# Attention and a dropping mixture of experts on one core: the output bank of the attention shared by two groups of heads

## The chip, the core and the metric

The kernel runs on one core of a Trainium2 chip. A core has a matrix engine (TensorE, PE in the rows), a vector engine (VectorE, DVE), a scalar engine (ScalarE, ACT), a general engine (GpSimd, POOL) and a queue engine that issues DMAs (SyncE, SP). They run side by side and meet only through semaphores. The metric is the time of one execution on the device in microseconds, the median of several runs.

## The reference

```python
x = L0_attn_x                                  # (4, 512, 128)
xn = layernorm(x)
# attention: 16 heads of 8 channels, causal
qk = xn @ qk_w + qk_b;  v = xn @ v_w
attn = softmax(causal(q @ k.T / sqrt(8)))
new_attn = resid_gain * attn + skip_gain * eye - centre_gain * uniform   # uniform: 1/row in the lower triangle
s = (new_attn @ v) @ cproj_w
# mixture of experts: 16 experts, top 1, capacity int(1.25 * 2048 / 16) = 160; what is over it is dropped
probs = softmax(xn @ gate_w.T);  expert = argmax(probs)
y[t] = probs[t, expert] * relu(xn[t] @ w1[expert]) @ w2[expert]          # 128 -> 512 -> 128
out = x + s * silu(y)
```

Everything is float32.

## The kernel before

There are B = 4 sequences of S = 512 tokens, and 4 groups of G = 4 heads in each, so K = 16 groups k. For each group the scores are computed twice. `scores_by_query` (L804, bank `s1_bank`) has queries on the partitions, and VectorE takes the row maxima of them (`row_maxima`, L1156). POOL splits the maxima into three bf16 parts (`split_maxima`, L557), TensorE transposes them (`turn_max`, L905), ScalarE copies and four DMAs put them into rows of the stack of keys and queries. `scores_by_key` (L834, `s2_bank`) then gives the scores less the maximum, keys on the partitions; ScalarE takes the exponential into `probs` (L685), POOL zeroes the future in the diagonal blocks (`mask_probs`, L546), and `weigh_values` (L869) multiplies with the values.

`v_aug` holds, per token and head, the 8 values and a 1, so that a product with it gives 8 sums and the softmax's denominator: 9 weight columns. The four heads of a group write to partitions 32j to 32j + 8 of the one bank `o_bank`, over the four blocks of keys kb. When a group is done, `copy_o` (L368) copies the bank to `oT_sb` (on ScalarE, in the last three stages on VectorE), `turn_o` (L887) turns it by four transposes into one of the two banks `mi_bank`, and `normalise` (L1170, VectorE) takes the reciprocal of the denominators (`rec`), multiplies by the gain (`recg`), applies it (`onorm`) and adds the result to `attn`. `attn` holds what skip and centre gains add (`prefix_values`, L526, POOL; `sum_values`, L894, TensorE; `take_off_means`, L1188, VectorE).

The order is written by hand (L61 to L153). Stage k of 5 turns holds the scores by key of group k, the scores by query of group k + 2, and the weighing, copy and transposes of group k - 1: weighing in turns 0 and 2, `copy_o` in turn 3, `oT` in turn 4. So the transposes of an even group stand in an odd stage, and the other way round. The experts fill stages 2 to 12: `hid` (two halves, hidden matmuls L926, ScalarE's relu L708), `res` (result L936, VectorE's copy L1238), and `resT`, which turns four blocks of results back to token rows (L914, VectorE's copy L1241) for a DMA to HBM. From stage 13 on POOL gathers the results per token (`gather`, L517) and multiplies them by their probability (`gate`, L573).

All these small products take the two `mi_bank` in turn. `uses` (L156) is the list of uses in the order of the program: use n has bank n % 2 and waits until use n - 2 is freed (`take`, L324). Every engine's order comes from the same table, so each executes its instructions in a fixed order.

At the start VectorE normalises the first sequence (L1061 writes `xn`), TensorE transposes it, and q and k are computed, split in three bf16 parts and placed in the stack by DMA. POOL meanwhile fills constants: part of the stack (L492), the ones in `v_aug` (L495), and some masks.

## Time and profile before

| what | value |
|---|---|
| runs (3) | 272.61, 272.63, 273.52 us; median 272.63 |
| the profiled execution | 272.06 us, of which the span from first to last instruction is 270.3 |
| PE busy | 215.1 us, 80% |
| DVE busy | 171.7 us, 64% |
| ACT busy | 136.2 us, 50% |
| POOL busy | 129.9 us, 48% |
| mean granted clock of TensorE | 0.872 of full speed |

Busy time says how long an engine had an instruction at work, and not that it set the end. The timeline gives each instruction's start and length in us from the start of the span, and in brackets how long its engine sat idle before it and which instruction of another engine ended that. Equal neighbours are merged (x4). The ends of matmuls are modelled, so neighbours overlap a little.

### The profile page before, as it was taken

The numbers are of one execution on the slowest core, as the hardware profiler recorded it, in microseconds if no ns is written. First come the engines' busy times: TensorE is split into PE (matmuls) and PEld (weight loads), VectorE is DVE, ScalarE is ACT, GpSimd is POOL, SyncE is SP. The second block draws the span as 40 slices with busy tenths as digits, with TensorE's granted clock in tenths as the row PEclk, the third lists the DMA queues.
The fourth block names the chain that finished last, engine by engine and source line by source line (L and its number), as shares of the span: only waits on it lengthen the run. The fifth ranks groups of instructions, "written<-read, shape, count | busy, mean of one in ns | idle before, by whom it ended". The sixth has DMA issues, their size and how long they took to land.

```text
span 270.3 us, 4766 instructions
## 1 busy us (share of the span) xinstructions
PE 215.1 (80%) x1631; PEld 115.5 (43%) x1631; DVE 171.7 (64%) x510; ACT 136.2 (50%) x278; POOL 129.9 (48%) x222
## 2 busy tenths in 40 slices
PE   5638479495679998999898899989998995896352
PEld 1326232131253654656464456455564641363022
DVE  6964979356318776786778676868867695112043
ACT  4521403263346776745565574556665656548110
POOL 7044417788264618632631344052413316788824
PEclk9975955579759999999999999999999999689655
DMA  6199501124900112195232406940510001111105
GB/s 187 28 217 257 171 2 49 42 89 135 257 19 2 49 34 80 25 231 178 78 83 79 119 2 152 237 122 4 156 43 2 2 3 49 41 40 41 27 0 155
DMA packets 29785, 23.58 MB, mean 87 GB/s; under 512 B 3121, under 2 KB 26050, under 8 KB 29762
## 3 DMA queue, kind: packets, MB, share of 16 engines
q1 hardware_dynamic: 28704, 21.20, 30.0%
q0 software_dynamic: 1024, 2.07, 2.7%
q8 instruction: 13, 0.21, 0.4%
q14 instruction: 10, 0.08, 0.1%
q10 hardware_dynamic: 34, 0.01, 0.0%
HBM read 12.09 MB, written 4.72 MB: 62 GB/s over the span
## 4 chain that ended last, share of the span: by engine, by line
PE 50%; DVE 18%; POOL 10%; issue 9%; DMA 7%; ACT 3%; SPq 1%; POOLq 0%; DVEq 0%; ACTq 0%
PE o_bank L881 10%; PE s_bank L854 8%; PE mi_bank L926 6%; DVE s_bank L1164 5%; PE mi_bank L936 5%; PE s_bank L817 5%; POOL xn L521 4%; PE mi_bank L751 3%; DMA slot_sb<-slot_rows 3%; PE s_bank L831 3%; POOL slot_rows L513 2%; DMA stack<-parts 2%; DVE mx L1168 2%; PE mi_bank L914 2%; POOL probs L554 2%
## 5 line engine op out<-in xcount | busy, mean ns | idle before, releaser
L685 ACT ACTIVATE probs<-s_bank 128x512 f32<-128x512 f32 x160 | 87.2, 600 | 49.1 <-PE s_bank L854 48.9
L1164 DVE CUSTOM_DVE_ANT_0 s_bank<-s_bank,causal 128x384 f32<-128x384 f32 (+1 forms) x128 | 78.0, 644 | 44.3 <-PE s_bank L817 43.2
L554 POOL TENSOR_SCALAR_AFFINE_SELECT probs<-probs 128x512 f32<-128x512 f32 x64 | 39.9, 636 | 88.1 <-ACT probs L685 88.0
L817 PE MATMUL s_bank<-stack 64*128 64x512 bf16 (+3 forms) x256 | 58.6, 326 | 6.2 <-DVE mx L1164 3.1
L854 PE MATMUL s_bank<-stack 64*128 64x128 bf16 (+3 forms) x256 | 49.3, 316 | 1.7 <-ACT probs L685 1.4
L881 PE MATMUL o_bank<-probs,v_aug 128*9 128x256 f32 (+3 forms) x512 | 44.3, 465 | 6.8 <-POOL probs L554 4.3
L1168 DVE TENSOR_REDUCE mx<-s_bank 128x2 f32<-128x512 f32 (+1 forms) x64 | 32.7, 553 | 0.6 <-PE s_bank L831 0.4
L926 PE MATMUL mi_bank<-slot_xT,w_sb 128*128 128x160 f32 x128 | 22.6, 311 | 7.2 <-DVE onorm L1181 2.8
L854 PEld LDWEIGHTS s_bank<-stack 64*128 64x128 bf16 x256 | 14.9, 96 | 31.4 <-ACT probs L685 18.3
L817 PEld LDWEIGHTS s_bank<-stack 64*128 64x128 bf16 x256 | 19.9, 96 | 19.0 <-DVE mx L1164 10.3
L881 PEld LDWEIGHTS o_bank<-probs,v_aug 128*9 128x9 f32 x512 | 11.3, 93 | 31.6 <-issue 25.8
L926 PEld LDWEIGHTS mi_bank<-slot_xT,w_sb 128*128 128x128 f32 x128 | 18.1, 190 | 9.9 <-DVE onorm L1181 3.5
L708 ACT ACTIVATE hid<-mi_bank 128x320 f32<-128x320 f32 x32 | 13.5, 448 | 16.4 <-PE mi_bank L926 16.3
L936 PE MATMUL mi_bank<-hid,w_sb 128*128 128x160 f32 x128 | 20.8, 306 | 1.0 <-DVE cum_part L1195 1.0
L513 POOL DMA_INDIRECT slot_rows<-xn,idx x16 | 15.8, 990 | 8.7 <-issue 4.3
L936 PEld LDWEIGHTS mi_bank<-hid,w_sb 128*128 128x128 f32 x128 | 17.8, 190 | 2.1 <-DVE cum_part L1195 1.7
L521 POOL DMA_INDIRECT xn<-result_rows,idx x16 | 16.4, 1024 | 4.4 <-issue 4.4
L1164 DVE DVE_READ_ACCUMULATOR2_ANT mx<- 128x1 f32 x128 | 18.0, 140 | 0.0
L365 DVE COPY oT_sb<-o_bank 128x512 f32<-128x512 f32 x3 | 2.1, 691 | 23.9 <-PE o_bank L881 23.9
L717 ACT ACTIVATE mx_rows<-mi_bank 48x128 bf16<-48x128 bf16 x16 | 4.3, 268 | 19.3 <-PE mi_bank L908 19.3
L831 PE MATMUL s_bank<-causal,identb 128*128 128x256 bf16 x64 | 13.5, 295 | 0.0
L891 PE MATMUL mi_bank<-identf,oT_sb 128*128 128x128 f32 x64 | 11.5, 309 | 1.1 <-DVE oT_sb L365 0.9
(132 smaller groups left out, 264.0 us busy)
## 6 DMA issues: line engine op xcount, KB each, us to landing
w_sb<-in_L_ffn_w SPq DMA_DIRECT2D x32, 256.0 KB, 3.3
stack<-parts SPq DMA_DIRECT2D x24, 256.0 KB, 4.3
slot_rows<-slot_sb SPq DMA_DIRECT2D x1, 1280.0 KB, 6.9
result_rows<-slot_sb SPq DMA_DIRECT2D x5, 256.0 KB, 2.4
x_sb<-in_L_attn_x SPq DMA_DIRECT2D x4, 256.0 KB, 4.1
stack<-mx_rows SPq DMA_DIRECT2D x64, 3.0 KB
out<-w_sb SPq DMA_DIRECT2D x3, 256.0 KB, 2.3
slot_rows<-xn,idx POOLq DMA_INDIRECT x16, 2.2
```

The source lines that it names most:

```text
L513: pool.indirect_dma_start(slot_rows, bass.IndirectOffsetOnAxis(ap=idx[:, t:t + 1].bitcast(U32), axis=0), xn[:, t, :], None, bounds_check=S ...
L521: pool.indirect_dma_start(fg[:, t, :], None, result_rows, bass.IndirectOffsetOnAxis(ap=idx[:, t:t + 1].bitcast(U32), axis=0), bounds_check ...
L554: nc.gpsimd.affine_select(out=v, in_=v, compare_op=ALU.is_ge, fill=0.0, base=0, pattern=[[0, G], [1, P]], channel_multiplier=-1).then_inc( ...
L685: nc.scalar.activation(probs[:, k % 2, S2_ITEMS[at], :], s2_bank[n % S2_BANKS][:, :], ACT.Exp, scale=SCALE).then_inc(s2_free, 1)
L817: mm = nc.tensor.matmul(pt[:, j * w:(j + 1) * w] if len(blocks) > 1 else pt[:, 0:w], stack[rows, b, g * GP + j, 0, qt * P:(qt + 1) * P], s ...
L831: nc.tensor.matmul(diag, identb[:, :], neg, start=False, stop=True, skip_group_check=True)\
L854: mm = nc.tensor.matmul(pt[:, at:at + w], stack[rows, b, g * GP + j, 1, kb * P:(kb + 1) * P], stack[rows, b, g * GP + j, 0, kb * P:S], sta ...
L881: mm = nc.tensor.matmul(o_bank[32 * j:32 * j + HD + 1, kb * P:S], v_aug[:, b * QT + kb, g * G + j, :], probs_of(k % 2, j, kb), start=(kb = ...
L926: mm = nc.tensor.matmul(m[:, j * CAP:(j + 1) * CAP], w1_sb[:, e % WR, at:at + P], slot_xT[:, e * CAP:(e + 1) * CAP], start=True, stop=True ...
L936: mm = nc.tensor.matmul(m[:, 0:CAP], w2_sb[:, e % WR, c, :], hid[:, e % 2, c, :], start=(c == 0), stop=(c == FC - 1))
L1164: nc.vector.tensor_tensor_reduce(bank, bank, causal[:, S - w:S], 1.0, NEG, ALU.add, ALU.max, mx[:, k % 2, half, j, qt:qt + 1]).then_inc(s1 ...
L1168: nc.vector.tensor_reduce(mx[:, k % 2, half, :, qt], scores, AX.X, ALU.max).then_inc(s1_free, 1)
```

## The change

Two groups of heads, an even one and the odd one behind it, now share `o_bank`. `v_aug` becomes a view of a new tensor `v_row`, in which every head's 9 columns have 9 zero columns in front. For an even group the matmul takes the 18 columns from a head's values on (values, then the next head's zeros); for an odd group it takes the 18 that end with the head's values (zeros, then values). Each head then writes 18 partitions, and the odd group adds its sums in rows 9 to 17 while it adds zeros to rows 0 to 8. `start` is set only for the first block of the even group. Copy, transposes and normalising are placed for odd k alone, and `normalise` handles both groups: `rec` and `recg` have 32 numbers per partition in place of 16, `onorm` is two instructions of 128 numbers in place of one, and the addition to `attn` has 256 numbers in place of 128. `v_row` is zeroed once, by a memset on POOL ahead of the ones.

To make room for `v_row`, `hid` and `oT_sb` have one buffer in place of two, the router's `lg` and the statistics lie in `hid`, its `rt` in `rest`, and `cum_part` in `att_T`.

```diff
-        place("copy_o", k, k + 1, 3 if k < K - 1 else 0)
-        place("oT", k, k + 1, 4 if k < K - 1 else 0)
+        if k % 2:
+            place("copy_o", k, k + 1, 3 if k < K - 1 else 0)
+            place("oT", k, k + 1, 4 if k < K - 1 else 0)
...
-        v_aug = sb("v_aug", [P, NT, H, HD + 1])
+        BLK = HD + 1
+        v_row = sb("v_row", [P, NT, 2 * H * BLK])
+        v_aug = v_row[:, :, :].rearrange("p t (h r) -> p t h r", h=H)[:, :, :, BLK:]
...
-        hid = sb("hid", [P, 2, FC, CAP])
+        hid = sb("hid", [P, FC, CAP])
...
-        oT_sb = sb("oT_sb", [P, 2, S])
+        oT_sb = sb("oT_sb", [P, S])
...
+            nc.gpsimd.memset(v_row[:, :, :], 0.0).then_inc(const_step, 1)
+            pool.wait_ge(const_step, 6)
             nc.gpsimd.memset(v_aug[:, :, :, HD:HD + 1], 1.0).then_inc(ones_filled, 1)
...
-                if kb == 0:
-                    if k == 0:
-                        pe.wait_ge(o_filled, 1)
-                    else:
-                        pe.wait_ge(o_copied, k)
+                if k == 0 and kb == 0:
+                    pe.wait_ge(o_filled, 1)
+                elif k % 2 == 0 and kb == 0:
+                    pe.wait_ge(o_copied, k // 2)
                 for j in range(G):
-                    mm = nc.tensor.matmul(o_bank[32 * j:32 * j + HD + 1, kb * P:S], v_aug[:, b * QT + kb, g * G + j, :],
-                                          probs_of(k % 2, j, kb), start=(kb == 0), stop=(kb == final),
-                                          skip_group_check=True)
+                    at = (2 * (g * G + j) + 1 - k % 2) * BLK
+                    mm = nc.tensor.matmul(o_bank[32 * j:32 * j + 2 * BLK, kb * P:S], v_row[:, b * QT + kb, at:at + 2 * BLK],
+                                          probs_of(k % 2, j, kb), start=(kb == 0 and k % 2 == 0),
+                                          stop=(kb == final and k % 2 == 1), skip_group_check=True)
...
+                for e in range(2):
+                    weight = recg[:, :, e].rearrange("p t (j o) -> p t j o", o=1).to_broadcast([P, QT, G, HD])
+                    ins = nc.vector.tensor_tensor(onorm[:, :, e], ov[:, :, e, :, 0:HD], weight, ALU.mult)
+                ins.then_inc(free(f"oT{k}"), 1)
```

As eight uses leave the list, the two `mi_bank` come in another rhythm. On TensorE at the end of stage 5, behind the result of expert 4 (L936), before:

```order
L936 MATMUL mi_bank1<-hid,w2_sb 128x160 [waits mi_free0,mi_free1]
L936 MATMUL mi_bank1<-hid,w2_sb 128x160 x3
...
L891 MATMUL mi_bank0<-identf,oT_sb 128x128 [waits o_copied,mi_free0]
L891 MATMUL mi_bank0<-identf,oT_sb 128x128 x3
L926 MATMUL mi_bank1<-slot_xT,w1_sb 128x160 [waits mi_free1,w_ring2]
L926 MATMUL mi_bank1<-slot_xT,w1_sb 128x160
L926 MATMUL mi_bank0<-slot_xT,w1_sb 128x160 [waits mi_free0]
L926 MATMUL mi_bank0<-slot_xT,w1_sb 128x160
```

The same place after (the lines of the file are six further on):

```order
L942 MATMUL mi_bank1<-hid,w2_sb 128x160 [waits mi_free0,mi_free1]
L942 MATMUL mi_bank1<-hid,w2_sb 128x160 x3
...
L932 MATMUL mi_bank0<-slot_xT,w1_sb 128x160 [waits mi_free0,w_ring2]
L932 MATMUL mi_bank0<-slot_xT,w1_sb 128x160
L932 MATMUL mi_bank1<-slot_xT,w1_sb 128x160 [waits mi_free1]
L932 MATMUL mi_bank1<-slot_xT,w1_sb 128x160
```

Before, the second half of `hid` had the bank of `oT`; now it has that of the result before it. On POOL at the start of the program, before:

```order
L492 MEMSET stack 128x8x256
L495 MEMSET v_aug 128x256
L496 AFFINE_SELECT before<-onesb 128x128
L498 AFFINE_SELECT upto<-onesf 128x128
L500 IOTA ev 128x16
L502 IOTA row_i 128x4
L504 MEMSET slot_sb 128x2560
```

and after:

```order
L496 MEMSET stack 128x8x256
L499 MEMSET v_row 128x4608
L501 MEMSET v_row 128x256
L502 AFFINE_SELECT before<-onesb 128x128
L504 AFFINE_SELECT upto<-onesf 128x128
L506 IOTA ev 128x16
L508 IOTA row_i 128x4
L510 MEMSET slot_sb 128x2560
```

One memset of 4608 numbers per partition has come in ahead of the ones.

## Rows read from the trace of the kernel before

**Rows 1.** The page, part 1: busy us, share of the span, instructions.

```profile
PE 215.1 (80%) x1631; PEld 115.5 (43%) x1631; DVE 171.7 (64%) x510; ACT 136.2 (50%) x278; POOL 129.9 (48%) x222
```

**Rows 2.** Timeline of POOL, the first gather: start, length, instruction, idle before.

```profile
226.70 1.10 POOL L521 DMA_INDIRECT xn<-result_rows,idx  x1 [0.35 <-issue]
```

**Rows 3.** Timeline of TensorE, end of stage 5 and stage 6.

```profile
128.14 0.66 PE L891 MATMUL mi_bank<-identf,oT_sb 128*128 128x128 f32 x4
128.63 0.71 PE L926 MATMUL mi_bank<-slot_xT,w_sb 128*128 128x160 f32 x4
130.27 0.81 PE L926 MATMUL mi_bank<-slot_xT,w_sb 128*128 128x160 f32 x4 [0.93 <-DVE onorm L1181]
...
133.61 0.24 PE L908 MATMUL mi_bank<-identb,mx_parts 128*48 128x128 bf16 x1
...
137.84 1.25 PE L926 MATMUL mi_bank<-slot_xT,w_sb 128*128 128x160 f32 x8
```

**Rows 4.** Timeline of TensorE, ends of stages 1, 3 and 11.

```profile
80.08 1.11 PE L891 MATMUL mi_bank<-identf,oT_sb 128*128 128x128 f32 x4
...
102.76 0.60 PE L891 MATMUL mi_bank<-identf,oT_sb 128*128 128x128 f32 x4
104.65 1.42 PE L926 MATMUL mi_bank<-slot_xT,w_sb 128*128 128x160 f32 x8 [1.29 <-DVE rest L1053]
...
204.21 0.81 PE L926 MATMUL mi_bank<-slot_xT,w_sb 128*128 128x160 f32 x4 [0.93 <-DVE onorm L1181]
```

**Rows 5.** Timeline of POOL, end of stage 5 and start of stage 6.

```profile
129.83 0.46 POOL L537 TENSOR_TENSOR v_pre<-v_aug 128x128 f32<-128x128 f32 x1
...
133.07 0.22 POOL L571 TENSOR_TENSOR mx_parts<-mx_rest,mx_parts 128x16 bf16<-128x16 f32 x1
```

**Rows 6.** Timeline of VectorE, stage 2, and end of stage 6 with start of 7.

```profile
91.77 0.17 DVE L1178 TENSOR_TENSOR recg<-rec,gains 128x16 f32<-128x16 f32 x1
...
140.48 0.25 DVE L1175 RECIPROCAL rec<-mi_bank 128x16 f32<-128x16 f32 x1
140.77 0.61 DVE L1178 TENSOR_TENSOR recg<-rec,gains 128x16 f32<-128x16 f32 x1
141.41 0.29 DVE L1181 TENSOR_TENSOR onorm<-mi_bank,recg 128x128 f32<-128x128 f32 x1
...
145.48 0.68 DVE L1241 COPY slot_sb<-mi_bank 128x512 f32<-128x512 f32 x1
```

**Rows 7.** Timeline of TensorE, stage 7.

```profile
143.63 0.39 PE L817 MATMUL s_bank<-stack 64*128 64x256 bf16 x2 [0.26 <-DVE mx L1164]
...
146.22 0.81 PE L926 MATMUL mi_bank<-slot_xT,w_sb 128*128 128x160 f32 x4 [0.47 <-DVE slot_sb L1241]
```

**Rows 8.** Groups by line and shape: busy us, mean ns of one, idle before.

```profile
L1053 DVE SCALAR_TENSOR_TENSOR rest<-mi_bank,bias,parts 128x512 f32<-128x512 f32 x8 | 6.0, 750 | 6.7 <-ACT parts L640 6.6
L1195 DVE TENSOR_TENSOR cum_part<-mi_bank,cum_gain 128x512 f32<-128x512 f32 x4 | 2.8, 690 | 2.9 <-PE mi_bank L902 2.9
L1061 DVE TENSOR_SCALAR xn<-x_sb,mv,rstd 128x128 f32<-128x128 f32 x16 | 4.3, 338 | 0.0
L881 PEld LDWEIGHTS o_bank<-probs,v_aug 128*9 128x9 f32 x512 | 11.3, 93 | 31.6 <-issue 25.8 <-ACT probs L685 3.1
L926 PEld LDWEIGHTS mi_bank<-slot_xT,w_sb 128*128 128x128 f32 x128 | 18.1, 190 | 9.9 <-DVE onorm L1181 3.5 <-issue 3.0 <-DVE slot_sb L1241 2.8
```

**Rows 9.** Timeline of POOL: memsets of three sizes and one mask.

```profile
4.45 0.54 POOL L495 MEMSET v_aug<- 128x256 f32 x1
...
17.39 2.23 POOL L504 MEMSET slot_sb<- 128x2560 f32 x1 [11.80 <-DVE xn L1061]
...
90.75 1.80 POOL L607 MEMSET xn<- 128x2048 f32 x1
...
140.72 0.64 POOL L554 TENSOR_SCALAR_AFFINE_SELECT probs<-probs 128x512 f32<-128x512 f32 x1 [0.91 <-ACT probs L685]
```

**Rows 10.** Timeline of VectorE, normalising the first sequence.

```profile
6.10 1.11 DVE L1061 TENSOR_SCALAR xn<-x_sb,mv,rstd 128x128 f32<-128x128 f32 x4
```

More of the change, by code:

```diff
@@ L241, in attention_moe_block @@
         eps = sb("eps", [P, 1])
[L242 to L244 removed]
+        rec = sb("rec", [P, QT, 2, G])
+        recg = sb("recg", [P, QT, 2, G])
+        onorm = sb("onorm", [P, QT, 2, G, HD])
         cum_gain = sb("cum_gain", [P, QT, H])
[L246 removed]
+        cum_part = att_T[:, :].rearrange("p (t h d) -> p t h d", t=QT, h=H)
         def bank(name):
@@ L369, in copy_o @@
             eng.wait_ge(weighed, k + 1)
-            if k >= 2:
+            if k >= 3:
                 wait_full(eng, f"oT{k - 2}")
-            copy_out(eng, oT_sb[:, k % 2, :], o_bank[:, :]).then_inc(o_copied, 1)
+            copy_out(eng, oT_sb[:, :], o_bank[:, :]).then_inc(o_copied, 1)
         def copy_attT(eng, b, half=None):
@@ L707, in part @@
                     m = wait_full(act, f"hid{e}_{c}")
-                    nc.scalar.activation(hid[:, e % 2, 2 * c:2 * c + 2, :],
+                    nc.scalar.activation(hid[:, 2 * c:2 * c + 2, :],
                                          m[:, 0:2 * CAP].rearrange("p (c s) -> p c s", c=2), ACT.Relu)\
@@ L888, in turn_o @@
                 m = take(f"oT{k}")
-                pe.wait_ge(o_copied, k + 1)
+                pe.wait_ge(o_copied, k // 2 + 1)
                 for t in range(QT):
-                    mm = nc.tensor.transpose(m[:, t * P:(t + 1) * P], oT_sb[:, k % 2, t * P:(t + 1) * P], identf[:, :])
+                    mm = nc.tensor.transpose(m[:, t * P:(t + 1) * P], oT_sb[:, t * P:(t + 1) * P], identf[:, :])
                 mm.then_inc(full(f"oT{k}"), 1)
@@ L935, in expert_result @@
                 for c in range(FC):
-                    mm = nc.tensor.matmul(m[:, 0:CAP], w2_sb[:, e % WR, c, :], hid[:, e % 2, c, :],
+                    mm = nc.tensor.matmul(m[:, 0:CAP], w2_sb[:, e % WR, c, :], hid[:, c, :],
                                           start=(c == 0), stop=(c == FC - 1))
@@ L1179, in normalise @@
-                dve.wait_ge(norm_step, 2 * k + 2)
-                weight = recg[:, :, :].rearrange("p t (j o) -> p t j o", o=1).to_broadcast([P, QT, G, HD])
-                nc.vector.tensor_tensor(onorm[:, :, :, :], ov[:, :, :, 0:HD], weight, ALU.mult).then_inc(free(f"oT{k}"), 1)
+                ov = m[:, :].rearrange("p (t j r) -> p t j r", t=QT, j=G)[:, :, :, 0:2 * BLK]\
+                    .rearrange("p t j (e r) -> p t e j r", e=2)
+                nc.vector.reciprocal(rec[:, :, :, :], ov[:, :, :, :, HD]).then_inc(norm_step, 1)
```

32 lines of the change are left out of this document (16 added, 16 removed).

## The prediction

> **What bounds the kernel now.** The page's first part comes first: TensorE is busy for 80% of the span, VectorE for 64%, ScalarE for 50% and POOL for 48% [rows 1], so no engine is the bound everywhere and each stretch has to be read by itself. The timelines of the engines then give three zones. Up to about 76 us the program is a chain through all engines: normalising x, splitting q and k, placing them, routing, scattering. From 76 to about 226 us TensorE runs almost without a gap; its gaps are short waits for a bank that another engine has not freed. From 226 to 257 us POOL is the bound: sixteen gathers of a little over 1 us each, with masks and gates between them, begin at 226.70 [rows 2]. Then a short chain ends the program: last copy, transposes, normalising, projection. The change acts on all four.
>
> **Where the gain is.** Eight of the sixteen groups of four transposes go, those of the even groups of heads k, which stand in turn 4 of the odd stages k + 1. At full clock four take about 0.5 us (128.14 to 128.63) [rows 3]. But the bank that they took matters more than they. In stage 5 the second half of the next expert's hidden matmuls wants that same bank and waits 0.93 us for VectorE's normalising to free it (130.27); the transposes and both halves last from 128.14 to 131.08, while an unwaited pair of halves takes 1.25 [rows 3]. Without the transposes the second half takes the bank of the previous expert's result, which VectorE has already emptied. That is worth 1.7 us at that place. What is next there decides how much is kept:
> - Stage 11 is the same pattern (wait of 0.93 at 204.21 [rows 4]) and nothing of POOL's is late after it: 1.7.
> - In stages 5 and 9 POOL runs the running sums of v (from 129.83) and then splits the maxima, ending at 133.29 (133.07 plus 0.22) [rows 5]. TensorE's transpose of the maxima comes at 133.61 [rows 3] and can't come before. Only 0.3 can be kept; I take 0.2 each.
> - In stages 3 and 7 the rest of k is what is waited for (1.29 at 104.65 [rows 4]). The first half now starts at once at 102.76, the second still at 104.65: the end goes from 106.07 to about 105.35, so 0.7 each.
> - Stage 1 has its four at half the clock (1.11 [rows 4]); what follows is moved into the same slow stretch. So I count 0.5 for them and 0.3 for VectorE, which sat idle for their result: 0.8 (bounds 0.5 and 1.1).
> - In stage 13 ScalarE's copy ahead of the last exponentials goes (0 to 0.6, I take 0.3: the masks of POOL before it are nearly as late).
> The sum is 0.8 + 0.7 + 0.2 + 0.7 + 0.2 + 1.7 + 0.3 = 4.6 us. Stage 15's transposes lie under POOL's gathers and give nothing.
>
> **What is given back.** The remaining eight normalisings handle twice the numbers in one piece. The reciprocal takes 0.25 for 16 numbers where a product of 16 takes 0.17 [rows 6], so 16 more cost about 0.08; the product 0.02; a second `onorm` of 128 numbers 0.2 (0.29 less the overlap of two that don't wait); 128 more numbers in the addition 0.13. Together 0.45 us. They stand in turn 4 of the even stages, and there VectorE is the late one: from 140.48 to the end of its copy at 145.48 + 0.68 it has no gap, and TensorE waits for it at 143.63 and again at 146.22 [rows 6, 7]. The queue behind `normalise` is the expert's copy and the first maxima of the next stage, and TensorE's score banks wait for these. So I take the 0.45 as exposed at the six boundaries 2/3 to 12/13: 2.7 us. The last normalising is in the closing chain: another 0.45. Bounds: 0 and 3.6 for the eight.
>
> **Other edits.** The value matmuls have 18 weight columns in place of 9 and as many moving ones, so their own time stays. A load of 9 columns takes 93 ns and one of 128 takes 190 [rows 8], 0.8 ns a column, so 9 more cost 7 ns, times 512 = 3.8 us if all were exposed and 0 if none; the loads run beside matmuls here, so 0. Eight copies less on ScalarE (50% busy) are hidden except in stage 13. `hid` with one buffer adds no wait: ScalarE writes it only after a hidden matmul, which TensorE issues behind the last reader. `oT_sb` is written once per two stages. The wait for `o_copied` is asked for half as often. The shared scratch is all used one after another on one engine or behind a wait that was there.
>
> **What is added: a memset of 4.0 us on POOL at the start.** `v_row` has 4608 numbers per partition. 2048 take 1.80 and 2560 take 2.23 [rows 9], 0.85 ns for each more, so 4608 take 4.0, from 4.45, where the memset of the ones stands now [rows 9], to 8.45. For POOL itself that is free: its next large work is at 17.39 [rows 9], and the ones are wanted later than 9. But at 6.10 VectorE normalises the first batch of x (`xn`, four instructions in 1.11) [rows 10], the head of the start chain. Does it run beside that memset? The trace shows that the two engines can exclude each other: the product `recg` takes 0.17 alone and 0.61 where POOL masks from 140.72 to 141.36; it ends just behind it, so it was held and not slowed [rows 6, 9]. `recg` reads two tensors of SBUF. Beside a memset it is not held: 0.17 at 91.77, in the memset from 90.75 [rows 6, 9]. `xn` never meets POOL in this trace. It differs in kind: it reads one tensor, but seems to take two numbers at a time. One scalar per partition costs 60 ns (750 against 690 [rows 8]); `xn` has two, so of its 338 some 218 are left, where 128 numbers at single rate take 0.29 (`onorm`, [rows 6]). That is 70 ns less, the time of 64 numbers. A second stream of reads and writes needs the second path, the one on which `recg` met POOL, and then the writing memset holds it too. The bounds are 0 (it runs beside) and 3.6 (held to 8.45, which is 2.35, and POOL's five small instructions put in between its four). I take 2.4.
>
> The Trainium skill, page "SBUF — State Buffer", section "Who interferes with whom", says that a Vector instruction in a two-port mode and any GpSimd instruction exclude each other for the whole instruction, that a fp32 `tensor_scalar` within SBUF can enter such a mode, and that an instruction with two SBUF inputs meets only GpSimd's reads. The rows on `recg` agree with its last part; by its first part the start is 2.4 us later, without it the sum below stands at 271.1.
>
> **The sum.** The profiled execution took 272.06 us (span 270.3 and 1.76 around it). 272.06 − 4.6 + 2.7 + 0.45 + 2.4 = 273.0. The median of the runs is 0.57 above the profiled one, so the forecast is 273.6, 0.35% above 272.63: a saving in the middle paid back at the start.
>
> **The rivals.**
> 1. *`xn` runs beside the memset.* For it: `recg` does so, and the 60 ns per scalar are read off another operation; if two scalars cost what one does, `xn` is at single rate. Then the time is 273.6 − 2.4 = 271.2, range 270.2 to 271.9, just about 0.5% faster. It decides whether `xn` begins at 6.1 or 8.5. Chance 0.33.
> 2. *Held, and more.* POOL's five small instructions go in between the four `xn` (the first takes 0.54 [rows 9], all five an estimated 1.2), and TensorE, idle for 2.4 us more after its warm-up, falls to the lower clock for the products of q and k. One or both give 1 to 2 more: 275.2. This is the other clearly slower case. Chance 0.12.
> 3. *The longer normalising is hidden.* If TensorE, late for other reasons, covers the 0.45 at the six boundaries, 2.7 less: 268.5 with rival 1 and 270.9 with the hold. Against it: VectorE's unbroken row in [rows 6]. Chance 0.08.
> 4. *The weight loads show.* 18 columns make the groups of four matmuls wait for their weights: up to 3.8 more, about 276. Chance 0.04.
>
> **How the numbers follow.** The forecast has 0.43, the range of its own 272.7 to 274.5. Differences under 0.5% (1.36 us) can't be told from no change here, so same is 271.27 to 273.99. Faster: 0.18 of rival 1 and 0.07 of rival 3, 0.25. Same: 0.30 of the forecast, 0.15 of rival 1 and 0.01 of rival 3, 0.46. Slower: 0.13 of the forecast, 0.12 of rival 2 and 0.04 of rival 4, 0.29. The range 270.2 to 275.4 leaves out about 2 in 10: the ends of rivals 1 and 2, most of 3 and 4. As faster and slower both have weight, the single value says less than the two cases, 271.2 and 273.6.
>
> **What would show it.** In the profile after: `xn` of the first batch starting at 8.5 and not 6.1, and the first score matmuls about 2.4 later than before. The waits of 0.93 for `onorm` gone from stages 5, 9 and 11; in stages 5 and 9 a new wait of over 1 us for POOL's `mx_parts` in the row of the maxima's transpose. VectorE's four steps replaced by five of 0.45 us more; TensorE's waits for `mx` and `slot_sb` at the even-to-odd boundaries longer by as much. 18-column loads near 100 ns with no new waits. POOL's gathers starting later than before by the start's loss less about 1.9 (4.6 − 2.7). The forecast is wrong if `xn` is not held, or if another wait of TensorE takes the place of those that go.

## The result, and the profile after

The changed kernel takes 275.91 us (median of four runs, 275.33 to 276.81), the kernel before 272.62 beside it: a ratio of 1.0146, 95% interval 1.0112 to 1.0179. That is 3.3 us slower. The prediction said 273.6, range 270.2 to 275.4: the direction of its middle case, slightly slower, but the time is 0.5 above the upper end.

The page of the changed kernel, part 1, with the span above it:

```profile
span 275.1 us, 4656 instructions
...
PE 216.1 (79%) x1599; PEld 114.5 (42%) x1599; DVE 167.1 (61%) x485; ACT 133.2 (48%) x271; POOL 133.3 (48%) x223
```

Against [rows 1] VectorE has 4.6 us less work and ScalarE 3.0 less, and POOL 3.4 more. TensorE has 32 matmuls less and is yet busy 1.0 us longer. The start shows one reason. The timelines of POOL, VectorE and TensorE there:

```profile
4.45 3.93 POOL L499 MEMSET v_row<- 128x4608 f32 x1
8.44 0.61 POOL L501 MEMSET v_row<- 128x256 f32 x1
...
6.15 3.05 DVE L1067 TENSOR_SCALAR xn<-x_sb,mv,rstd 128x128 f32<-128x128 f32 x4
...
9.25 1.12 PE L750 MATMUL mi_bank<-identf,xn 128*128 128x128 f32 x4 [3.01 <-DVE xn L1067]
11.75 3.62 PE L757 MATMUL mi_bank<-slot_xT,wqk 128*128 128x512 f32 x4
...
25.87 0.61 PE L823 MATMUL s_bank<-stack 64*128 64x512 bf16 x2 [2.65 <-DMA stack<-parts]
```

TensorE at the same place in the kernel before:

```profile
7.27 0.66 PE L744 MATMUL mi_bank<-identf,xn 128*128 128x128 f32 x4 [0.52 <-DVE xn L1061]
...
8.70 1.96 PE L751 MATMUL mi_bank<-slot_xT,wqk 128*128 128x512 f32 x4
...
21.18 0.61 PE L817 MATMUL s_bank<-stack 64*128 64x512 bf16 x2 [2.68 <-DMA stack<-parts]
```

Two things are to be seen. The group `xn` takes 3.05 in place of 1.11 [rows 10]: it begins on time, at 6.15, but is held. No semaphore of the program joins it to the memset. So these two engines do not meet only through semaphores. And the four transposes behind it take 1.12, where they took 0.66 before; 1.11 is what four take at half the clock [rows 4]. The four products of q and k behind them (`wqk`) take 3.62 in place of 1.96. The first scores stand at 25.87; they stood at 21.18 before, so 4.7 later. The view of one tile's instructions tells the hold of a single one (duration in ns: least, median, greatest):

```profile
L1067 DVE TENSOR_SCALAR xn<-x_sb,mv,rstd x16: 336/338/2319, 6.1 to 21.7; 128x128 f32<-128x128 f32 x16
```

One of sixteen took 2319 ns. It began at 6.15 and so ended at 8.47, 0.1 after the memset's end (4.45 plus 3.93 is 8.38). The next rows are three stretches of the changed kernel. After a stretch and its length stand the busy times of the five engines and then the granted clock (1.00 is 2.4 GHz), which falls from the second stretch on:

```profile
0.00:7.00 7.00, 3.43 (x9) 1.11 (x9) 4.49 (x16) 2.83 (x5) 6.17 (x13) 1.00 0.63 180
7.00:12.00 5.00, 2.75 (x11) 2.32 (x12) 5.00 (x25) 0.84 (x3) 2.72 (x6) 0.69 0.09 17
12.00:16.00 4.00, 3.99 (x7) 1.38 (x7) 1.07 (x6) 1.22 (x2) 0.00 (x0) 0.53 0.00 0
```

For the rest of the program one instruction of each stage serves as a mark: TensorE's transpose of the split maxima (L908 before, L914 after). There are sixteen, numbered 0 to 15; number s + 2 ends stage s. The rows of number 7, which stood at 133.61 before [rows 3], and of number 15, and two boundaries between stages:

```profile
125.12 0.39 PE L823 MATMUL s_bank<-stack 64*128 64x256 bf16 x2 [0.26 <-DVE mx L1170]
127.70 0.81 PE L932 MATMUL mi_bank<-slot_xT,w_sb 128*128 128x160 f32 x4 [0.47 <-DVE slot_sb L1254]
...
138.28 0.22 PE L914 MATMUL mi_bank<-identb,mx_parts 128*48 128x128 bf16 x1 [1.41 <-POOL mx_parts L577]
...
234.57 0.27 PE L914 MATMUL mi_bank<-identb,mx_parts 128*48 128x128 bf16 x1 [3.34 <-POOL mx_parts L577]
```

How much later (+) or earlier each mark comes than before, and what a stage adds to that (worked out from these rows of both timelines):

| | mark 0 | s1 | s2 | s3 | s4 | s5 | s6 | s7 | s8 | s9 | s10 | s11 | s12 | s13 | mark 15 |
|---|---|---|---|---|---|---|---|---|---|---|---|---|---|---|---|
| after | +3.87 | +0.04 | +0.86 | -0.67 | +0.62 | -0.09 | +0.33 | -0.68 | +0.62 | -0.10 | +0.33 | -1.57 | +0.62 | +0.01 | +4.23 |

(Between marks 0 and 2 nothing moves by over 0.05.) The odd stages gain, the even ones lose, and the middle as a whole ends where it began: +0.36. The profiled execution is 4.75 longer than that of before (276.81 to 272.06): 3.87 from the start, 0.36 from the middle, 0.5 from the closing chain. It is the longest of its four runs. Part of that is chance: the load of `slot_sb` from memory in stage 1 took 9.2 us from issue to landing and 8.2 before (the view of DMAs, us to landing last). TensorE waits for it there, and s1 shows no gain.

```profile
slot_sb<-slot_rows SPq DMA_DIRECT2D x1, 0.5 KB, 9.2
```

The closing chain, with the wait for `attn`, 1.30 in the kernel before and 1.74 in the changed one:

```profile
262.20 1.08 PE L945 MATMUL mi_bank<-identf,attn 128*128 128x128 f32 x4 [1.30 <-DVE attn L1186]
...
266.94 1.09 PE L951 MATMUL mi_bank<-identf,attn 128*128 128x128 f32 x4 [1.74 <-DVE attn L1198]
```

### The profile page after: what moved, and what is told of

Read it like the earlier page. It is cut to its first block, busy times and chain, and to the rows that moved or that the text cites. A ratio compares the mean times of both kernels' runs of the same rounds, so it can differ in the third digit from the quotient of the medians.

```text
span 275.1 us, 4656 instructions
## 1 busy us (share of the span) xinstructions
PE 216.1 (79%) x1599; PEld 114.5 (42%) x1599; DVE 167.1 (61%) x485; ACT 133.2 (48%) x271; POOL 133.3 (48%) x223
## 4 chain that ended last, share of the span: by engine, by line
PE 43%; DVE 18%; POOL 15%; issue 10%; DMA 7%; ACT 3%; SPq 1%; POOLq 0%; DVEq 0%; ACTq 0%
PE o_bank L887 8%; PE s_bank L860 6%; PE mi_bank L932 5%; DVE s_bank L1170 5%; PE s_bank L823 4%; PE mi_bank L757 4%; POOL xn L527 4%; POOL probs L560 4%; PE mi_bank L942 4%; DMA slot_sb<-slot_rows 3%; POOL slot_rows L519 3%; DVE mx L1174 2%; PE s_bank L837 2%; DMA stack<-parts 2%; PE mi_bank L905 2%
## 5 line engine op out<-in xcount | busy, mean ns | idle before, releaser
L823 PE MATMUL s_bank<-stack 64*128 64x512 bf16 (+3 forms) x256 | 59.4, 325 | 7.2 <-DVE mx L1170 4.1
L887 PE MATMUL o_bank<-probs,v_row 128*18 128x256 f32 (+3 forms) x512 | 45.8, 476 | 6.7 <-POOL probs L560 6.7
L887 PEld LDWEIGHTS o_bank<-probs,v_row 128*18 128x18 f32 x512 | 12.4, 101 | 32.2 <-issue 27.5
L369 DVE COPY oT_sb<-o_bank 128x512 f32<-128x512 f32 x2 | 1.4, 692 | 29.6 <-PE o_bank L887 29.6
L914 PE MATMUL mi_bank<-identb,mx_parts 128*48 128x128 bf16 x16 | 3.9, 245 | 13.0 <-POOL mx_parts L577 13.0
```

Source lines behind the costliest of these rows:

```text
L823: mm = nc.tensor.matmul(pt[:, j * w:(j + 1) * w] if len(blocks) > 1 else pt[:, 0:w], stack[rows, b, g * GP + j, 0, qt * P:(qt + 1) * P], s ...
L887: mm = nc.tensor.matmul(o_bank[32 * j:32 * j + 2 * BLK, kb * P:S], v_row[:, b * QT + kb, at:at + 2 * BLK], probs_of(k % 2, j, kb), start=( ...
```

## The experiments

Twelve kernels. The first question was the start: is it the memset, is it VectorE's kind of instruction, and what part is TensorE's clock?

**1. The changed kernel with the zeros filled later.** v_row is not cleared at the start; POOL fills only the zero blocks, behind its second fill of keys, and TensorE waits for them.

```diff
-            nc.gpsimd.memset(v_row[:, :, :], 0.0).then_inc(const_step, 1)
...
             fill_keys(1)
+            nc.gpsimd.memset(v_row[:, :, :].rearrange("p t (h r) -> p t h r", h=H)[:, :, :, 0:BLK], 0.0)\
+                .then_inc(zeros_ready, 1)
...
+                    pe.wait_ge(zeros_ready, 1)
```

> The changed kernel, with the zero columns of v_row written later: the memset of 4608 numbers is taken from the start, and POOL fills only the zero blocks (2304 numbers, strided) behind its fills of the second sequence's stack. Theory: the whole loss at the start (first score matmul at 25.9 us instead of 21.2) comes from the memset beside xn. Then xn starts at 6.1 and takes 1.1 us, the first score matmul is at 21.2, and the time is 275.9 - 4.7 = 271.2, some 0.5% faster than before. Rival: the loss comes from the shared scratch or the stride of the values; then the first scores stay at 25 or later and the time near 275.9. Second rival: the late memset of 2.0 us or more now delays POOL's first prefix sums, and 1 to 2 us come back.

Measured: 272.1 us, ratio 1.0012 (0.9969 to 1.0054). In this kernel's timelines the group is back at 1.11, and the transposes at 0.66; the scores stand at 21.10.

```profile
6.12 1.11 DVE L1069 TENSOR_SCALAR xn<-x_sb,mv,rstd 128x128 f32<-128x128 f32 x4
...
7.29 0.66 PE L751 MATMUL mi_bank<-identf,xn 128*128 128x128 f32 x4 [0.91 <-DVE xn L1069]
```

So the place of one memset makes 3.8 us of the median. The profiled execution, 271.10, is what was expected; the median is 0.9 above it, in ten runs from 270.74 to 274.55. The second rival is excluded: the late memset, from 23.08 for 2.15, ends 4.8 before POOL's first sums of v.

**2. The kernel before with that memset and nothing else** (4608 numbers into a part of `stack` that is written again later).

```diff
+            nc.gpsimd.memset(stack[:, 1:3].rearrange("p b h i t -> p (b h i t)")[:, 0:9216].bitcast(F32), 0.0).then_inc(const_step, 1)
+            pool.wait_ge(const_step, 6)
             nc.gpsimd.memset(v_aug[:, :, :, HD:HD + 1], 1.0).then_inc(ones_filled, 1)
```

> The kernel before, with one thing added: a memset of 4608 numbers on POOL at the place where the change has its own, into a part of the stack that is filled again later. Theory: this alone gives the start of the changed kernel: xn held to about 8.5, first scores at 25.5 to 26, time 272.6 + 4 to 4.8 = 276.6 to 277.4, slower than the changed kernel itself. Rival: the memset costs nothing beside xn, time 272.6.

Measured: 276.05 us, ratio 1.0125 (1.0039 to 1.0211). The time is 0.6 below the expected range. In the profiled execution, 276.58, all sixteen marks are later by 4.50 to 4.55; no later stage gives any of it back or adds to it. The medians differ by 3.7 (276.05 less 272.37), with only four runs of this kernel.

```profile
6.12 3.05 DVE L1063 TENSOR_SCALAR xn<-x_sb,mv,rstd 128x128 f32<-128x128 f32 x4
...
9.23 1.11 PE L746 MATMUL mi_bank<-identf,xn 128*128 128x128 f32 x4 [2.39 <-DVE xn L1063]
...
25.51 0.61 PE L819 MATMUL s_bank<-stack 64*128 64x512 bf16 x2 [2.58 <-DMA stack<-parts]
```

**3. The same with fifteen matmuls in TensorE's warm-up in place of nine**, so that TensorE is idle for 1.65 ahead of the transposes and not 2.39.

```diff
-    WARM_FIRST, WARM_SECOND = 9, 1
+    WARM_FIRST, WARM_SECOND = 15, 1
```

> As the one before (kernel before plus the memset), with 15 warm-up matmuls of TensorE in place of 9, so that it stays busy until xn comes. Theory: the start's loss of 4.7 us is 2.0 of hold and 2.7 of a lower TensorE clock after an idle of 3.0 us; with the idle gone the first scores come 2.0 to 2.5 us later than before and the time is 274.6 to 275.2. Rival: the clock has other causes, and the time stays at 276.6 to 277.4.

Measured: 274.23 us, ratio 1.006 (1.003 to 1.009).

```profile
6.17 3.00 DVE L1063 TENSOR_SCALAR xn<-x_sb,mv,rstd 128x128 f32<-128x128 f32 x4
...
9.23 0.66 PE L746 MATMUL mi_bank<-identf,xn 128*128 128x128 f32 x4 [1.65 <-DVE xn L1063]
...
23.12 0.61 PE L819 MATMUL s_bank<-stack 64*128 64x512 bf16 x2 [2.66 <-DMA stack<-parts]
```

`xn` is held as long, but the transposes are at full clock, and the scores come at 23.12 in place of 25.51. At the first scores the start's price is so split in two: 1.94 is the hold (23.12 less 21.18), 2.4 is the clock that falls behind it (25.51 less 23.12). Further on the split is less exact. At the last mark this kernel is 1.43 later than the kernel before and experiment 2 is 4.55 later, so the clock's part is 3.1 there; by the medians it is 1.8 of 3.7. The edit also changes two things at once, a longer time of work and a shorter idle time, and doesn't tell which of them keeps the clock up.

**4. The changed kernel, its early memset kept, with the first `xn` by an instruction of two tensor inputs** (the same sum; `rstd` comes as a broadcast tensor and not as a scalar per partition).

```diff
+                    if b == 0:
+                        ins = nc.vector.scalar_tensor_tensor(
+                            out=xn[:, t, :], in0=x_sb[:, t, :], scalar=mv[:, t, 0:1],
+                            in1=rstd[:, 0, t:t + 1].to_broadcast([P, D]), op0=ALU.subtract, op1=ALU.mult)
+                        continue
```

> The changed kernel with its early memset, where the first sequence's xn is made by four scalar_tensor_tensor instructions (second input: the reciprocal deviation, repeated) in place of four tensor_scalar. Theory: tensor_scalar is held because it runs at double rate and takes the path that POOL writes through; an instruction with two inputs at single rate is not held by a POOL instruction that only writes. Then xn runs at 6.1 beside the memset in about 1.1 to 1.3 us and the time is about 271.2 to 271.5. Rival: any VectorE instruction between SBUF and SBUF is held by the memset; then xn takes 3 us and the time stays at 275.9.

Measured: 271.63 us, ratio 0.9996 (0.9954 to 1.0038).

```profile
4.45 3.93 POOL L499 MEMSET v_row<- 128x4608 f32 x1
...
6.13 1.14 DVE L1068 SCALAR_TENSOR_TENSOR xn<-x_sb,mv,rstd 128x128 f32<-128x128 f32 x4
```

The view of the tile gives each of the four (ns: least, median, greatest):

```profile
L1068 DVE SCALAR_TENSOR_TENSOR xn<-x_sb,mv,rstd x4: 346/347/352, 6.1 to 6.9; 128x128 f32<-128x128 f32 x4
```

Beside the same memset nothing is held. It is the kind of VectorE instruction that decides, as the prediction argued from `recg`. That the held kind works on two numbers at a time, as the prediction reckoned, no run tries by itself. The four cost 1.14 in place of 1.11. Experiment 1 and this one are two cures of one thing, and leave the changed kernel level with the one before. With the start out of the way the second question is why the middle gives so little. The table has the marks of all kernels on which it rests:

| | mark 0 | s1 | s2 | s3 | s4 | s5 | s6 | s7 | s8 | s9 | s10 | s11 | s12 | s13 | mark 15 |
|---|---|---|---|---|---|---|---|---|---|---|---|---|---|---|---|
| 4 (`xn` cured) | -0.96 | -1.54 | +0.81 | -0.68 | +0.62 | -0.11 | +0.34 | -0.68 | +0.62 | -0.10 | +0.33 | -1.56 | +0.61 | +0.01 | -2.26 |
| 5 (half normalising) | -0.73 | -1.39 | -0.01 | -0.68 | +0.18 | -0.11 | -0.01 | -0.69 | +0.19 | -0.10 | -0.02 | -1.57 | +0.18 | +0.01 | -4.69 |
| 6 (18 columns) | +0.15 | 0.00 | +0.02 | +0.01 | +0.17 | +0.01 | +0.01 | +0.02 | +0.17 | +0.02 | +0.01 | +0.02 | +0.16 | +0.04 | +0.84 |
| 7 (moved) | +2.44 | -0.77 | -0.19 | -0.04 | -0.84 | +0.90 | -0.62 | -0.24 | -0.84 | +0.90 | -0.61 | -0.57 | -0.86 | +0.83 | -0.44 |
| 8 (sums earlier) | -0.45 | -0.99 | +0.86 | -0.68 | +0.63 | -1.58 | +0.36 | -0.68 | +0.63 | -1.57 | +0.36 | -1.57 | +0.61 | +0.01 | -4.04 |
| 10 (both) | -0.25 | -1.62 | -0.13 | -0.04 | -0.85 | -0.58 | -0.59 | -0.24 | -0.85 | -0.57 | -0.60 | -0.56 | -0.86 | +0.82 | -6.88 |

**5. Half the normalising.** Kernel 4, but the even group's part of the reciprocal, product, `onorm` and addition is left out, so its half of `attn` stays unfinished; VectorE does as much per normalising as in the kernel before.

```diff
-                nc.vector.reciprocal(rec[:, :, :, :], ov[:, :, :, :, HD]).then_inc(norm_step, 1)
+                nc.vector.reciprocal(rec[:, :, 1, :], ov[:, :, 1, :, HD]).then_inc(norm_step, 1)
...
-                nc.vector.tensor_tensor(av, av, onorm[:, :, :, :, :].rearrange("p t e j d -> p t (e j d)"), ALU.add)\
+                nc.vector.tensor_tensor(av, av, onorm[:, :, 1, :, :].rearrange("p t j d -> p t (j d)"), ALU.add)\
```

> The changed kernel with a2_stt's xn, and with the normalising cut to the odd group's half: the even group's part of the reciprocal, the product, onorm and the addition to attn is left out, so VectorE does what it did for one group before. Theory (the 0.45 of the longer normalising is exposed at the even-to-odd boundaries and in the closing chain): from each even landmark to the next odd-to-even one the loss falls by 0.45, from 0.33 to 0.81 in a2_stt to -0.1 to 0.35, six times, so the last transpose of maxima is 2.7 earlier than in a2_stt against the start, and the tail 0.45 earlier. What is left of the losses, about 0.17 at boundaries 4/5, 8/9 and 12/13, is that of the 18-column loads, as in c4_columns. Rival (the loss there is another wait): the losses stay at 0.3 to 0.8.

Measured: 267.43 us (one execution). The losses of the six even stages fall from 3.33 together to 0.51, one by one by 0.82, 0.44, 0.35, 0.43, 0.35 and 0.43. The wait in the closing chain goes from 1.75 back to 1.30:

```profile
257.57 1.08 PE L951 MATMUL mi_bank<-identf,attn 128*128 128x128 f32 x4 [1.30 <-DVE attn L1200]
```

This is the prediction's 0.45 at six boundaries and at the end, measured: 2.8 and 0.45. In stages 6 and 10 it is 0.1 less. In stage 6 `recg` lies beside POOL's mask with and without the change and is held both times, 0.61 [rows 6] and 0.52. In stage 2 it is more: there the longer addition lies beside a mask of POOL (0.64 long, from 96.49) and takes 0.80, where it takes 0.42 in stage 6 (both of the changed kernel):

```profile
96.61 0.80 DVE L1198 TENSOR_TENSOR attn<-attn,onorm 128x256 f32<-128x256 f32 x1
...
145.14 0.35 DVE L1183 RECIPROCAL rec<-mi_bank 128x32 f32<-128x32 f32 x1
145.53 0.52 DVE L1186 TENSOR_TENSOR recg<-rec,gains 128x32 f32<-128x32 f32 x1
146.09 0.49 DVE L1192 TENSOR_TENSOR onorm<-mi_bank,recg 128x128 f32<-128x128 f32 x2
146.61 0.42 DVE L1198 TENSOR_TENSOR attn<-attn,onorm 128x256 f32<-128x256 f32 x1
```

What is left, 0.18 in stages 4, 8 and 12, has another cause.

**6. The kernel before with 18 weight columns** (the head's nine and the nine zeros behind them, from the wide `v_row`, filled late). Every group is copied, turned and normalised by itself, as before. But `v_row` needs its room here too, so this kernel also has `hid` with one buffer and most of the change's shared scratch. The last head has no zeros behind it and keeps nine.

```diff
-                    mm = nc.tensor.matmul(o_bank[32 * j:32 * j + HD + 1, kb * P:S], v_aug[:, b * QT + kb, g * G + j, :],
+                    n = 2 * BLK if g * G + j < H - 1 else BLK
+                    mm = nc.tensor.matmul(o_bank[32 * j:32 * j + n, kb * P:S], v_row[:, b * QT + kb, at:at + n],
```

> The kernel before, with only the value matmuls' weights changed: 18 columns (the head's nine and nine zeros) in place of 9, from the wide v_row, with the zero blocks filled late by POOL, behind the second fill of keys; groups of heads are copied, turned and normalised one by one as before. Theory (the loads run beside matmuls): the 18-column loads take 101 ns in place of 93 and add nothing, the time is that of the kernel before within 0.3%. Rival (the loads are exposed): 512 times 8 ns = 4 more, 276.7, ratio 1.015. In between, a part of the 3.4 lost at the even-to-odd boundaries would be theirs.

Measured: 272.79 us, ratio 1.0037 (1.0004 to 1.007). That is a little over the 0.3% that was expected at most. Its marks lose 0.69 in all, of it 0.50 in stages 4, 8 and 12: the same places and sizes as the rest in experiment 5. The two sizes of load in this one kernel, by groups (busy us, mean ns of one):

```profile
L890 PEld LDWEIGHTS o_bank<-probs,v_row 128*18 128x18 f32 x480 | 12.4, 102 | 32.4 <-issue 25.9 <-ACT probs L691 4.0
L890 PEld LDWEIGHTS o_bank<-probs,v_row 128*9 128x9 f32 x32 | 2.3, 93 | 0.0
```

Nine columns more cost 9 ns a load, 4.3 us in 480 loads. The rival's 4 us is excluded. But the 0.50 is not that of the loads, as was expected. Stages 4, 8 and 12 are those in which `sum_values` sums the next sequence's values. Its first matmul and what follows the sums, in stage 4 of the kernel before and then of this one:

```profile
114.50 1.12 PE L899 MATMUL mi_bank<-v_aug,upto 128*128 128x512 f32 x2
...
116.11 0.60 PE L891 MATMUL mi_bank<-identf,oT_sb 128*128 128x128 f32 x4
```

```profile
114.71 1.25 PE L908 MATMUL mi_bank<-v_row,upto 128*128 128x512 f32 x2
...
116.48 0.60 PE L900 MATMUL mi_bank<-identf,oT_sb 128*128 128x128 f32 x4
```

From the first to the second it is 1.61 before and 1.77 here, 0.16 more, the loss of the stage. These matmuls read the same number of values, but a head's eight now lie 18 numbers from the next head's and not 9. The first kind's mean goes from 644 to 709 ns, and it is 708 or 709 in every kernel here with `v_row` and 644 or 645 in every one with the narrow `v_aug`. What is left for all the wider loads is at most 0.2 us, so "nothing" was right for them.

**7. The odd groups' transposes and normalising moved one stage on**, to turn 1 of the next odd stage, where VectorE waits.

```diff
-            place("oT", k, k + 1, 4 if k < K - 1 else 0)
+            if k == K - 1:
+                place("oT", k, k + 1, 0)
...
+    for k in range(1, K - 1, 2):
+        place("oT", k, k + 2, 1)
```

> The changed kernel with the first batch's xn by an instruction with two tensor inputs (as in a2_stt, where it was not held), and with the transposes and the normalising of each odd group k moved one stage on, from turn 4 of the even stage k + 1 to turn 1 of the odd stage k + 2, behind the hidden matmuls, where VectorE has gaps. In the run a2_stt the loss at the six even-to-odd boundaries was 0.3 to 0.9 each, 3.4 in all. Theory (the longer normalising is exposed because VectorE is the late one in the even stages): these losses go and the waits of 0.26 for mx and 0.47 for slot_sb with them; but the transposes and their bank come back into the odd stages, which gives back at most what the even ones lose. 2 to 3.4 less than a2_stt's 271.6: 268.2 to 269.6, ratio to the kernel before 0.985 to 0.99. Rival (the loss at the boundaries is TensorE's or POOL's and has nothing to do with where the normalising lies): no change against a2_stt, 271.6, or worse, since the bank of oT is again in the way of the second half of the hidden matmuls (0.9 at each of five stages, 276).

Measured: 269.38 us, ratio 0.9903 (0.9871 to 0.9934), 2.3 under kernel 4. The even stages, which lost 3.33, now gain 3.96. But the odd ones, which gained 4.66, lose 1.01: stages 5, 9 and 13 give 0.8 to 0.9 back each. The idle time ahead of the reciprocal shows the gap into which it now falls:

```profile
124.89 0.36 DVE L1191 RECIPROCAL rec<-mi_bank 128x32 f32<-128x32 f32 x1 [1.34 <-PE mi_bank L900]
```

The expectation's 2 to 3.4 is met in the medians. In the marks it is 1.6 from mark 2 to 15, but stage 1, which the move doesn't touch, is 0.77 worse than in kernel 4 through its load; without stage 1 it is 2.4. This kernel's profiled execution is its longest, 272.04, and its start tells why. `xn` is not held and TensorE idle for only 0.51, and yet:

```profile
7.36 1.11 PE L753 MATMUL mi_bank<-identf,xn 128*128 128x128 f32 x4 [0.51 <-DVE xn L1071]
```

The transposes are at half the clock and the scores come 2.8 later than in the kernel before, at 24.01. The other six executions took 268.47 to 269.92. So the clock can fall there without any hold, in some executions.

**8. The running sums of v on POOL at turn 2 instead of turn 4** of stages 1, 5 and 9, ahead of the split of the maxima, in kernel 4.

```diff
-        place("prefix", b, (b - 1) * NG + 1, 4)
+        place("prefix", b, (b - 1) * NG + 1, 2)
```

> The changed kernel with a2_stt's xn and with the running sums of v on POOL placed at turn 2 instead of turn 4 of stages 1, 5 and 9, ahead of the split of the maxima. Theory: in stages 5 and 9 the change saved 1.7 on TensorE but TensorE then waits 1.4 for POOL's mx_parts, which stand behind the running sums; with these earlier the wait goes, and about 1.2 is kept in each of the two stages (and up to 0.3 in stage 1): 2.4 to 2.8 less than a2_stt, 269.0, ratio 0.987. Rival (TensorE would be held there by something else just as long, as by rest or s2 banks, or the sums are late where they are used): within 0.5 of a2_stt's 271.6.

Measured: 268.51 us, ratio 0.9903 (0.9867 to 0.994), 3.1 under kernel 4. Stages 5 and 9 each give 1.47 more, where 1.2 was expected. In kernel 4, then in this one:

```profile
131.78 0.22 PE L914 MATMUL mi_bank<-identb,mx_parts 128*48 128x128 bf16 x1 [1.40 <-POOL mx_parts L577]
```

```profile
131.42 0.24 PE L914 MATMUL mi_bank<-identb,mx_parts 128*48 128x128 bf16 x1
```

The wait of 1.40 is gone and nothing takes its place. POOL's chain was what ate the gain in these two stages.

**9. The same move alone in the kernel before.** Its diff is that of 8.

> The kernel before with only the running sums of v on POOL moved from turn 4 to turn 2 of stages 1, 5 and 9. Theory (in the kernel before TensorE is late there by itself, through the bank of oT, and POOL's chain ends only 0.3 earlier): at most 0.3 at each of the two stages, 0 to 0.6 in all, ratio 0.998 to 1. With c2_stt_prefix's 3.1 against a2_stt this says that the moved sums pay only together with the change. Rival (POOL's chain costs the kernel before as much): 2.5 to 3 less, 269.5, ratio 0.99.

Measured: 271.79 us, ratio 0.9998 (0.9974 to 1.0023); no stage differs by over 0.1. Before the change TensorE was late there through the bank of `oT` by itself. Two chains ended together, and each hides what the other is worth: taking one away gave 0.1 a stage, the other 0.0, both 1.6.

**10. Both moves in kernel 4.** It has the diffs of 4, 7 and 8.

> Both moves together. If the two theories hold and the places are independent, the gains add: 271.6 - 2.7 - 2.5 = 266.4, ratio 0.977 to the kernel before. If the normalising behind the hidden matmuls takes the bank that the second half wants in stages 5 and 9, where POOL's chain hid it so far, the sum is smaller: 268 to 269.

Measured: 266.01 us, ratio 0.9821 (0.9775 to 0.9867). It beats both kernels. By the medians it is 2.3% under the one before, by the ratio 1.8%, and whether it is over 2% the interval leaves open. The two moves simply add: stages 5 and 9 lose 1.0 each to the move of 7 and gain 1.47 from that of 8, together 0.47 over kernel 4, so that they gain 0.58 against the kernel before. The medians say the same, 2.3 and 3.1 apart and 5.6 together.

**11. Half the memset in the kernel before** (2304 numbers, 2.01 us long).

```diff
+            nc.gpsimd.memset(stack[:, 1:3].rearrange("p b h i t -> p (b h i t)")[:, 0:4608].bitcast(F32), 0.0).then_inc(const_step, 1)
+            pool.wait_ge(const_step, 6)
```

> The kernel before with the memset of b1_memset cut to 2304 numbers, 1.97 us, from 4.45 to about 6.4. Theory (the first xn waits for the end of the whole POOL instruction, and TensorE falls to its lower clock only after the longer idle time): the first xn ends about 0.3 later than before, xn's group takes 1.4 in place of 1.11, and the first score matmuls come 0.3 to 0.4 later (21.5), with the products of q and k at full clock. Rival (the cost goes with the memset's length or its bytes, not its end): half of b1_memset's 4.5, 23.4.

Measured: 274.28 us (one execution), scores at 23.35. This is the miss of the series.

```profile
4.46 2.01 POOL L495 MEMSET stack<- 128x2304 f32 x1
...
6.13 1.35 DVE L1063 TENSOR_SCALAR xn<-x_sb,mv,rstd 128x128 f32<-128x128 f32 x4
...
7.53 0.66 PE L746 MATMUL mi_bank<-identf,xn 128*128 128x128 f32 x4 [1.24 <-DVE xn L1063]
8.97 3.65 PE L753 MATMUL mi_bank<-slot_xT,wqk 128*128 128x512 f32 x4
```

The hold is as expected: 1.35 in place of 1.11, ending with the memset, so it goes by the end of POOL's instruction and not by its length. But the scores are 2.2 later, of which the hold is 0.24. The products of q and k take 3.65, where kernel 4 did the same four in 1.96: the clock fell here, after an idle time of 1.24, in the middle of the work. With one execution it can't be told whether the short hold brought that or whether it would have come anyway, as in 7.

**12. Kernel 10 with ten matmuls in the warm-up**, one more, to close the idle time ahead of the transposes.

> The version with both moves and one more matmul in the warm-up, 10 in place of 9, so that TensorE's idle time ahead of the first transposes falls from 0.96 (0.5 in the kernel before) to 0.1 to 0.5. Of c3_stt_moved_prefix's six runs four took 265.7 to 266.1 and two 268.5 and 268.7; c1_stt_moved's profiled run has the first transposes at half the clock, in 1.11, with no hold of xn, and its scores 2.8 later. Theory (this fall of the clock in some executions depends on the idle time ahead of the first transposes): nearly all runs at 265.7 to 266.1, median 265.9, ratio 0.977. Rival (it doesn't depend on it): still some runs near 268.5.

Measured: 265.77 us, ratio 0.9779 (0.9737 to 0.982), six runs from 264.30 to 266.82. None is near 268.5, where two of kernel 10's six were. That agrees with the theory, but two of six against none of six is too little to show it. It is the fastest kernel here, by a margin over kernel 10 that these runs don't resolve.

## Why the prediction missed

**The step that failed is the term of 2.4 us for the start.** The mechanism in it was right: `xn` is held behind the whole memset, because of its kind; the one held instruction took 2.3 and the scores lost 1.94 to it. What was mis-sized is what the hold sets off. The start costs 4.5 us in the trace (experiment 2: 4.50 to 4.55 in every mark) and 3.7 to 4.3 by the medians (experiment 2 against the kernel before, and the changed kernel against kernel 4). Of the 4.5 some 2.4 are there because TensorE, left idle, works at the lower clock for the transposes and the products of q and k. The prediction had this as part of rival 2, with 0.12 of the chance and 1 to 2 us; it is 2.4, and in the changed kernel it is what the profile shows. 273.6 and 2.1 more are 275.7, within 0.3 of the time measured. That comes so close in part by luck: from mark 0 to mark 15 kernel 4 gains 1.3 where 1.9 was forecast, which makes 276.3, and by the medians the start's excess is 1.3 to 1.9 and not 2.1. In the changed kernel's own profiled execution the middle missed by more than the start: it gained nothing (+0.36), by 2.3 less than forecast, and that execution is 0.9 above its median. The rows to size it were in the trace before: four transposes at 0.66 and at 1.11, and the four products of q and k at full clock, 1.96, behind the first of these.

Details of "what would show it" were also off. It had `xn` starting at 8.5. It starts at 6.15 and ends late; the held instruction is shown here as a long one, and not as a late one. It had TensorE's waits for `mx` and `slot_sb` at the even-to-odd boundaries longer by 0.45. They are 0.26 and 0.47 as before; the whole boundary comes later instead, and only experiment 5 shows why. And it had POOL's gathers later by the start's loss less 1.9; they begin at 230.92, 4.2 later, as the middle gained nothing. One sum is off by 0.1: without the start's term it gives 271.2, as in rival 1, and not 271.1.

The Trainium skill, page "SBUF — State Buffer", section "Who interferes with whom", says that such an instruction and any GpSimd instruction exclude each other for their whole length. The trace agrees: 2319 ns for the kind with one tensor input, to the memset's end, and 347 beside the same memset with two tensor inputs. Of the clock, the Trainium skill, page "TensorE: Matmul & The Clock Gate", section "Part 1: The HAM clock gate (the "warmup" mystery)", says that the number of slow matmuls at the start of the same kernel differs from run to run. Experiment 7 agrees: its one profiled execution, with scores 2.8 later, took 272.04, and its other six 268.47 to 269.92.

Point by point, the rest:

- **Gains of the odd stages, 4.6.** Measured on a start without the hold (kernel 4): 4.66. Stages 3, 5, 7, 9 and 11 were forecast as 0.7, 0.2, 0.7, 0.2 and 1.7 and came as 0.67, 0.09, 0.68, 0.10 and 1.57 in the changed kernel. Stage 1 was under-sized: 0.8 against 0.99 to 1.54 in the kernels with the same order there (1, 4, 5, 8), where the arrival of the `slot_sb` load scatters it; in the changed kernel's own profile it was zero. Stage 13 gave nothing, where 0.3 was taken. That the sum came out is luck in these two.
- **What keeps stages 5 and 9 small: POOL's chain.** Right, with the new wait named ahead (1.41 and 1.40), and shown by experiments 8 and 9.
- **0.45 given back at six boundaries, 2.7.** Right: 2.8 by experiment 5, though stage 2 makes 0.8 of it, since the addition is held there. Rival 3, that it would be hidden, is excluded. The total loss there is 3.38, since the slower sums of v add 0.5.
- **0.45 in the closing chain.** Right: 1.30 to 1.74, and back to 1.30.
- **Wider loads, 0.** Right: 7 ns each were forecast, 8 to 10 measured, and at most 0.2 us shows. Rival 4's 3.8 is excluded.
- **The sums of v, which the prediction did not name.** A term put at nothing without a reason: with the heads' values 18 numbers apart they take 0.16 longer in stages 4, 8 and 12, 0.5 us in all (rows of experiment 6).
- **`xn` not held (rival 1, 0.33).** Excluded by experiments 1, 2 and 4.
- **POOL's small instructions between the four `xn` (the other half of rival 2).** Not seen. The held instruction ends at 8.47 and the group of four at 9.20, so the other three follow at their usual pace and none stands between. It was POOL that took longer beside them: the first of its masks, 0.28 in the kernel before, took 0.43.

Two differences remain in the profile's own sum. From the first scores to mark 0 the changed kernel makes up 0.8 of its 4.7, and kernels 1 and 4 gain 0.4 to 1.0 in the same stretch; there TensorE's clock returns to the full level somewhere between 24 and 28 us, and the place differs by execution (granted 0.62 in the kernel before, 0.95 in kernel 4). And the load of `slot_sb` took 1.0 of what stage 1 should have gained. Both are part of the scatter of about 1 us between runs, and neither was tried by itself.

**What stays open:** what makes the clock fall at the start in some executions without a long idle time. It stayed at the full level after idle times of 0.49, 0.52, 0.63, 0.87, 0.91, 0.96 and 1.06, and of 1.65 behind a longer warm-up; it fell after 0.51, 1.24, 2.39 and 3.01. So a long idle time goes with the fall, but a short one is no safeguard. (In experiment 11, that of 1.24, it fell only behind the transposes; in experiment 5, behind 0.52, the transposes took 0.79 and the products the full pace.) Each of these is one execution.

## What to carry to other kernels

A setup instruction on POOL is not free because POOL is idle and its result is wanted late: look at what VectorE runs beside it, first of all at the head of a start chain, and put a memset where VectorE reads two tensors or nothing, or change the form of the VectorE instruction. Beside a mask of POOL the two-tensor kind is held as well (0.61 for 0.17 [rows 6]). When a hold or wait is added just behind TensorE's warm-up, price the clock too: here it cost at least as much (2.4 at the first scores) as the hold (1.9). When a layout is changed, look at every instruction that reads the tensor, and not only at those for which it was changed: the sums of v cost 0.5. And where a saving is given back at the next boundary, look for the second chain that ends at the same place: with the start cured, the changed kernel was level with the one before; two moves in the order, one of them worth nothing in the kernel before, made it 2% faster.

## What the runs showed that was not expected

- The fall of the clock at the start comes with the hold and also without it: it costs 2.2 to 2.8 us in two executions whose `xn` is on time or 0.24 late (experiments 7 and 11). Among the runs of kernel 10, 265.7 to 266.1 four times and 268.5 and 268.7, the distance is about the same, though no trace of the two long ones tells whether that is the cause.
- TensorE's matmuls that read v slowed from 644 to 709 ns when the same values lay 18 numbers apart per head in place of 9.
- The granted clock of a stretch and the length of its matmuls don't always agree. In experiment 2 the stretches up to 16 us are given as 1.00, while its transposes took 1.11. In kernel 7 the stretch from 7 to 12 us is given as 1.00, while its four transposes took 1.11, the time at half the clock, and its products went at the same pace:

```profile
7.00:12.00 5.00, 4.64 (x13) 3.07 (x14) 3.43 (x26) 0.98 (x4) 2.55 (x6) 1.00 0.05 7
```

Where the clock matters, read the duration of one known shape beside the column.
